# Norm order, rope position, table loads and the queue of the attention-output loads in an attention and projection kernel

## What was changed

VectorE runs each ramp tile's norm ahead of the next tile's statistics for all tiles, and the ropes of a tile after the next tile's norm and statistics. SyncE issues the tables after the eighth tile has landed, and no longer the four large loads of attention outputs, which ScalarE's queue issues, on semaphores of their own. The first weight difference is formed ahead of the last output copy. Functions that only moved are left out.

```diff
@@ semaphores
+        a0_ld = {n: sem(f"a0_ld_{n}") for n in ("11", "12", "22", "21")}
@@ sync_program
-            sp.wait_ge(x_ld[1], 16)
+            sp.wait_ge(x_ld[7], 16)
             sp.dma_start(out=COS, in_=cos_in.ap()).then_inc(s_tab, 16)
...
-                elif ev == ("q", H - 1, 0, 7):
-                    sp.wait_ge(r_pe, ROPE_IDX["q", H - 1, 0] + 1)
-                    sp.wait_ge(at_st[0], 16 * 28)
-                    at_load("11", 0, 0, 14, 0)
-                    at_load("12", 1, 0, 14, 0)
-                elif ev == ("q", H - 1, 1, 7):
-                    sp.wait_ge(r_pe, ROPE_IDX["q", H - 1, 1] + 1)
-                    sp.wait_ge(at_st[1], 16 * 28)
-                    at_load("22", 2, 0, 14, 1)
-                    at_load("21", 3, 0, 14, 1)
@@ tensor_program
-            pe.wait_ge(ot_dv, NP)
...
             def gate(hs, blk):
-                pe.wait_ge(a_ld["22" if blk else "11"], 32 + 16 * hs)
-                pe.wait_ge(a_ld["21" if blk else "12"], 32 + 16 * hs)
+                pe.wait_ge(a_ld["22" if blk else "11"], 16 + 16 * hs)
+                pe.wait_ge(a_ld["21" if blk else "12"], 16 + 16 * hs)
@@ scalar_program
+            def at_load(n, unit, i):
+                ac.dma_start(out=FA[unit][:, 0:14, :],
+                             in_=s_at.ap()[i, int(n[1]) - 1, :, 0:14, :]).then_inc(a0_ld[n], 16)
...
                     if ev[3] == 7:
                         r_copy(ROPE_IDX["q", ev[1], ev[2]])
+                    if ev == ("q", H - 1, 0, 7):
+                        ac.wait_ge(at_st[0], 16 * 28)
+                        at_load("11", 0, 0)
+                        at_load("12", 1, 0)
+                    elif ev == ("q", H - 1, 1, 7):
+                        ac.wait_ge(at_st[1], 16 * 28)
+                        at_load("22", 2, 1)
+                        at_load("21", 3, 1)
@@ vector_program
+            late = []
+
+            def late_ropes():
+                while late:
+                    ev = late.pop(0)
+                    if ev[0] == "k":
+                        if ev[1] == 0:
+                            v.wait_ge(s_tab, 16 * 5)
+                        k_rope(ev[1])
+                    else:
+                        q_rope(ev[1], ev[2])
+
             x_stats(0)
             x_norm(0)
             x_stats(1)
             for ev in RAMP:
                 if ev[0] == "t" and ev[3] == 0:
                     r = 4 * ev[1] + ev[2]
-                    if r < 4:
+                    if r + 1 < NX:
                         x_norm(r + 1)
                     if r + 2 < NX:
                         x_stats(r + 2)
-                    if r >= 4 and r + 1 < NX:
-                        x_norm(r + 1)
-                elif ev[0] == "k" and ev[2] == 7:
-                    if ev[1] == 0:
-                        v.wait_ge(s_tab, 16 * 5)
-                    k_rope(ev[1])
-                elif ev[0] == "q" and ev[3] == 7:
-                    q_rope(ev[1], ev[2])
+                    late_ropes()
+                elif ev[0] in ("k", "q") and ev[-1] == 7:
+                    late.append(ev)
+            late_ropes()
...
             def a_form(hs, code):
-                need = 32 + 16 * hs
+                need = 16 + 16 * hs
...
                 elif code == 2:
+                    if hs == 0:
+                        v.wait_ge(a0_ld["22"], 16)
+                        v.wait_ge(a0_ld["21"], 16)
...
                     if ev == ("q", H - 1, 3, 7):
-                        v.wait_ge(a_ld["11"], 16)
-                        v.wait_ge(a_ld["12"], 16)
+                        v.wait_ge(a0_ld["11"], 16)
+                        v.wait_ge(a0_ld["12"], 16)
...
                 elif ev[0] == "t":
                     g = ev[1]
+                    if g == NP - 1:
+                        v.wait_ge(pv_pe, 4 * NP)
+                        b_form(0, 3)
                     v.wait_ge(t_pe, g + 1)
...
-            v.wait_ge(pv_pe, 4 * NP)
-            b_form(0, 3)
             for C in range(NCP):
```

More of the change, by code:

```diff
@@ L1080, in vector_program, with b_form @@
                         x_stats(r + 2)
-                    if r >= 4 and r + 1 < NX:
-                        x_norm(r + 1)
-                elif ev[0] == "k" and ev[2] == 7:
-                    if ev[1] == 0:
-                        v.wait_ge(s_tab, 16 * 5)
-                    k_rope(ev[1])
-                elif ev[0] == "q" and ev[3] == 7:
-                    q_rope(ev[1], ev[2])
+                    late_ropes()
+                elif ev[0] in ("k", "q") and ev[-1] == 7:
+                    late.append(ev)
+            late_ropes()
+            def b_form(C, code):
+                r = BR[C]
+                v.drain()
+                s22, s12, s11, s21 = BS[r["s22"]], BS[r["s12"]], BS[r["s11"]], BS[r["s21"]]
+                if code == 3:
+                    v.wait_ge(b_ld["s22"], 16 * (C + 1))
+                    v.wait_ge(b_ld["s12"], 16 * (C + 1))
+                    if C >= 1:
+                        v.wait_ge(c_pe, done(C - 1, 4))
+                    op = v.tensor_tensor(BS[r["t"]], s12, s22, op=OP.subtract)
+                elif code == 1:
+                    v.wait_ge(b_ld["s11"], 16 * (C + 1))
+                    if C < NCP - 1:
+                        v.wait_ge(c_pe, done(C, 1))
+                    op = v.tensor_tensor(BS[b_slot(C, 1)], s11, s22, op=OP.add)
+                elif code == 7:
+                    v.wait_ge(b_ld["s21"], 16 * (C + 1))
+                    v.wait_ge(c_pe, done(C, 0))
+                    op = v.tensor_tensor(s22, s21, s22, op=OP.add)
+                elif code == 4:
+                    op = v.tensor_tensor(s21, s21, s11, op=OP.subtract)
+                else:
+                    op = v.tensor_tensor(s12, s12, s11, op=OP.add)
+                op.then_inc(bf_dv, 1)
             def a_form(hs, code):
@@ L1187, in group_scale @@
                 v.drain()
[L1189 to L1212, removed]
             def evac(C, p):
```

## The program it belongs to

```python
x = x + layernorm(attn(layernorm(x)))
x = x + layernorm(ffn(layernorm(x)))

def attn(x):
    Q = x @ Wq.T            # 32 heads
    K = x @ Wk.T; V = x @ Wv.T      # one shared head of 128
    Qr = Q * cos + rotate_half(Q) * sin
    Kr = K * cos + rotate_half(K) * sin
    for each window of 512 keys, every 256:
        a = sigmoid(Qw @ Kw.T * SCALE); a = a / a.sum(-1)
        out = blend of the two windows' a @ Vw, by a linear alpha
    return out @ Wo.T

def ffn(x):
    gate = softmax(x @ W_gate.T); thr = sigmoid(x @ W_thr + b_thr) / 8
    w = where(gate >= thr, gate - thr, 0); w = w / w.sum(-1)
    return x @ W_base.T + b_base + 2 * moe(x, w, A_w, B_w)   # 8 experts, rank 16
```

## Baseline

| | us |
|---|---|
| median of 3 executions | 3235.66 |
| lowest, highest | 3229.51, 3338.97 |
| the profiled execution | 3228.16 |
| its span on the core shown (core 5) | 3226.4 |
| TensorE busy (matmul) | 3068.3 (95%) |
| VectorE busy | 2195.5 (68%) |
| ScalarE busy | 1152.6 (36%) |
| TensorE idle before L629 (tile transposes), waiting for VectorE's norm | 71.9 in 14 waits, longest 21.0 |
| TensorE idle before L722 (output transposes), waiting for VectorE's copy | 32.8 in 6 waits, longest 10.9 |
| start of the eighth tile's statistics (tile 7, counted from 0) | 76.61 |

### One profiled run, no edit

How to read it: one execution, slowest core, us unless ns; L and a number is a source line. 1 busy time by engine, 2 the same in 40 slices (tenths; PEclk the granted TensorE clock), 3 DMA queues, 4 the chain that set the end, 5 groups by cost and what they waited for, 6 DMA issues and landing times.

```text
span 3226.4 us, 70543 instructions; the slowest of 8 cores (3208.6 to 3226.4 us)
## 1 busy us (share of the span) xinstructions
PE 3068.3 (95%) x25840; PEld 2306.9 (72%) x25840; DVE 2195.5 (68%) x4871; ACT 1152.6 (36%) x1870; POOL 139.7 (4%) x271
## 2 busy tenths in 40 slices
PE   3899999999999999997999999999999999999995
PEld 2565555555555555555888888889989999988883
DVE  6755666766666666657555587767687776876775
ACT  2445665665556666652000003332123331000004
POOL 1000000000000000000000000000000000011100
PEclk7999999999999999998999999999999999999998
DMA  9919778668866676694333465656555657467688
GB/s 167 163 21 120 105 107 117 109 106 114 124 106 106 103 123 107 105 125 172 120 102 97 146 222 182 213 193 221 201 192 189 215 200 235 156 181 230 196 261 324
DMA packets 121760, 506.32 MB, mean 157 GB/s; under 512 B 14544, under 2 KB 66768, under 8 KB 84944
## 3 DMA queue, kind: packets, MB, share of 16 engines
q0 software_dynamic: 30512, 246.65, 40.5%
q1 hardware_dynamic: 90912, 255.16, 24.1%
HBM read 529.09 MB, written 203.50 MB: 227 GB/s over the span
## 4 chain that ended last, share of the span: by engine, by line
PE 83%; DMA 6%; DVE 5%; DVEq 2%; issue 1%; another core or an unknown queue 1%; ACT 1%; SPq 0%; POOL 0%; ACTq 0%; POOLq 0%
PE pb L795 44%; PE pb L606 25%; PE pb L710 5%; DMA s_at<-WREG 4%; PE pb L694 3%; DMA BIG<-xin 1%; DVE stx L1022 1%; PE pb L769 1%; PE pb L722 1%; PE pb L688 1%; PE pb L690 1%; DMA XREG<-s_y 1%; PE pb L819 1%; PE pb L801 1%
## 5 line engine op out<-in xcount | busy, mean ns | idle before, releaser
L795 PE MATMUL pb<-WREG,BIG 128*128 128x256 bf16 x12160 | 1371.9, 273 | 13.3 <-DVE WREG L1203 6.9
L795 PEld LDWEIGHTS pb<-WREG,BIG 128*128 128x128 bf16 x12160 | 1190.7, 98 | 154.5 <-issue 14.5
L606 PE MATMUL pb<-BIG,WREG 128*128 128x512 bf16 x4256 | 1086.8, 380 | 0.5 <-ACT BIG L879 0.5
L606 PEld LDWEIGHTS pb<-BIG,WREG 128*128 128x128 bf16 x4256 | 396.8, 98 | 338.3 <-issue 5.2
L913 ACT ACTIVATE WREG<-pb 128x512 bf16<-128x512 f32 x704 | 414.7, 599 | 297.2 <-PE pb L694 245.4
L936 ACT COPY XREG<-pb 128x512 f32<-128x512 f32 x158 | 90.2, 586 | 788.5 <-PE pb L795 421.7
L710 PEld LDWEIGHTS pb<-XREG,WREG 128*128 128x128 bf16 x3072 | 220.6, 98 | 112.8 <-issue 2.9
L923 ACT COPY XREG<-pb 128x387 f32<-128x387 f32 x512 | 246.9, 482 | 149.5 <-PE pb L710 147.1
L710 PE MATMUL pb<-XREG,WREG 128*128 128x129 bf16 x3072 | 263.7, 221 | 0.8 <-ACT WREG L913 0.5
L795 PE MATMUL pb<-BIG 128*128 128x256 bf16 x2112 | 239.9, 273 | 0.0
L795 PEld LDWEIGHTS pb<-BIG 128*128 128x128 bf16 x2112 | 206.4, 98 | 23.6
(11 more groups left out here) (165 smaller groups left out, 2688.2 us busy)
## 6 DMA issues: line engine op xcount, KB each, us to landing
WREG<-s_w SPq DMA_DIRECT2D x96, 1024.0 KB, 6.7
WREG<-wq POOLq DMA_DIRECT2D x32, 1024.0 KB, 12.0
s_w<-wo POOLq DMA_DIRECT2D x32, 1024.0 KB, 24.9
s_w<-wb POOLq DMA_DIRECT2D x32, 1024.0 KB, 22.0
BIG<-s_w SPq DMA_DIRECT2D x32, 1024.0 KB, 7.0
BIG<-xin POOLq DMA_DIRECT2D x20, 1024.0 KB, 60.6
s_x<-xin POOLq DMA_DIRECT2D x16, 1024.0 KB, 32.0
s_at<-WREG SPq DMA_DIRECT2D x128, 128.0 KB, 12.0
```

What stands on the lines that cost most here:

```text
L606: mm = pe.matmul(bank[:], lhs[:, kt * 128:kt * 128 + 128], BT[:, x0:x0 + 4, kt * 128:kt * 128 + 128], start=(kt == 0), stop=(kt == KT - 1))
L795: mm = pe.matmul(out, stationary(hs, unit, k, tt), b[:, 256 * k:256 * k + 256], start=(k == 0), stop=(k == 15 and not moe))
```

## Timing with the edit

Change in run time: +0.22%.

| | before | after |
|---|---|---|
| median | 3235.56 us (21 executions) | 3243.33 us (21 executions) |
| lowest | 3223.88 us | 3232.22 us |
| ratio after to before | | 1.0022, 95% interval 1.0012 to 1.0031 |
| the profiled execution | 3228.16 us | 3232.22 us |
| its span on the slowest core | 3226.4 us (core 5) | 3230.2 us (core 3) |

A forecast was written before the change was run, and what follows sets the result against it. TensorE was taken as nearly continuous except for waits in the ramp and at the junction. Ramp 4 us, junction net 10 us and weight difference 1 us sum to 15 us off 3231: 3217 us, 8 in 10 between 3203 and 3231.

The forecast's parts named there:

- 4 us of ramp: Ramp: small waits of about 5 us go while tile 8 starts near 110 us, as today; 4 us saved.
- the junction of attention and projection: Attention to output projection: loads in their own queue free the stores, net 10 us, plus 1 us from the weight difference.
- The ramp's small waits: Ramp, TensorE's waits from 1.35 us before tile 10 up to the twentieth tile: about 5 us together should go.
- The table hold: Ramp: VectorE waits for all five tables before the first rope, to about 108 us; tile 8 starts near 110 us.
- The order of norms: Ramp: with the norm first and the ropes later, small TensorE waits, about 5 us together, should go.
- The case named for a slower end: Whole kernel: tables land some 10 us later than estimated and junction gives back nearly all its gain, about 3240 us.
- The first weight difference ahead of the last copy: Junction: forming the first weight difference before the last copy gains 1 us.

## Looking back

### Why the prediction was wrong

The forecast was a kernel 15 us faster, 3217 us with a range to 3231; measured was a kernel 0.22% slower (interval 0.12% to 0.31%), some 7 us. The main cause of what was measured: the tables, issued only after the eighth tile, hold VectorE at its first rope until the last small table has landed, and that gives back all that the new order of norms wins. With the tables back at their old place the changed kernel ran at 0.9955 of the kernel before, and with only the three small tables moved ahead at 0.9949; the first score product of full width then came at 236.0 and 232.5 us, where it comes at 250.8 us in the changed kernel.

The forecast had this hold in its sum, a little too short. Its 15 us were 4 us of ramp and 11 us from the junction of attention and projection, and the step that failed is the junction: it came out 4 us longer. That the changed kernel with its tables early gains just about the 15 us forecast is chance, as there they come from the order of norms and not from the junction.

- The ramp's small waits, forecast to go: right. After tile 8 TensorE waits no more, which gives 5.4 us.
- The table hold: right in kind, short in size. The eighth tile was to land near 68 us and did at 68.8. VectorE was to be held to about 108 us and tile 8 to start near 110; it was held to 111.0 us and tile 8 started at 115.05, against 108.89 before. The forecast counted the last table's 40.4 us from the tile's landing, but that table left 2.9 us behind the first; and 4.0 us of ropes and norm came between the hold's end and tile 8, where it had 2. The ramp was to be 4 us shorter; its end came 0.9 us later, as a mean over the cores.
- The order of norms, weighed only by its small waits: that misses most of its worth. Without the hold, norms first are worth 17 us: on one chip the first score product of full width came at 252.7 us with the ramp of the kernel before, at 235.6 and 236.0 us with norms first and tables early, and at 253.4 us with norms first and tables late. Most of the 17 us are won by tile 8. In the kernel before its statistics were done at 93.0 us, but its norm stood behind the next tile's statistics, and these waited for that tile's load until 101.0 us; tile 8 started at 108.89 us, and with norms first and tables early at 98.99. VectorE's timeline of the kernel before:

```profile
92.68 0.37 DVE L1029 BATCH_NORM_AGGREGATE mvx<-stx 128x2 f32<-128x48 f32 x1
...
101.00 4.85 DVE L1022 BATCH_NORM_STATS2 stx<-BIG 128x6 f32<-128x512 bf16 x8 [5.98 <-DMA BIG<-xin]
...
107.29 1.35 DVE L1039 TENSOR_SCALAR BIG<-BIG,rnx 128x4096 bf16<-128x4096 bf16 x1
```

- The junction, forecast 11 us shorter: this is the step that failed. It said that in a queue of their own the large loads no longer hold up the stores, so that waits of 13.11 and 4.71 us go. They grew: 27.2 us in all against 19.2, and the stretch from the loads' issue to the projection's second product grew from 103.6 us to 107.8 (means of the cores that set the time, the four with the longest spans). With nothing but the queue changed in the kernel before, the waits were 25.9 to 29.5 us and the stretch 105.8 to 110.7 us; with the queue taken back in the kernel with tables early, 18.9 to 20.1 us and 102.0 to 103.3 us.
- Why the step was wrong could for the longest wait be read in the trace of before. The copy that waited 13.11 us reuses the buffer of four groups earlier, whose store was issued at 1389.4 us, and the first large load only at 1401.1 us. SyncE's queue in the kernel before, where x2 stands for two stores, the second at 1399.4 us, and for two loads; then a piece of the chain of waits in the middle of the attention stage (start, length, what):

```profile
1389.40 10.36 SPq L382 DMA_DIRECT2D s_at<-WREG  x2
1401.12 0.88 SPq L369 DMA_DIRECT2D BIG<-s_at  x2
```

```profile
517.00 46.16 DMA s_at<-WREG
```

- A store issued ahead of the loads in the same queue isn't queued behind them. This one took 51.6 us all the same, while the DMA engines were 97% busy (1390 to 1441 us); and in the middle of the attention stage, beside GpSimd's casting transfers and with no large load of attention outputs about, one store took 46 us. That wait belongs to the shared engines, not to the order in SyncE's queue. Only the store behind the wait of 4.71 us was issued after the first two loads, and it landed at 1462.3 us, just behind the second of them (1461.9 us); there the order may count, but no run shows a gain from freeing it.
- What the third queue changed: the stores issued ahead of the loads took 58.9 and 63.3 us where they had taken 51.6 and 50.6, and GpSimd's last five 1 MB transfers beside them landed on average 11.6 to 12.3 us apart where it had been 8.8 to 9.3 us (on the cores that set the time; with the queue alone changed 11.2 to 12.1 us). That the loads from a third queue now take their turns beside the stores and GpSimd's transfers, where in SyncE's queue they stood behind the stores, agrees with this; no run watches the turns themselves. The Trainium skill (DMA: Bandwidth & Descriptors, section "Queues, rings and completion order") says that each DMA engine goes round between the queues that have work, a packet at a time; by that rule a third busy queue lengthens the stores' round, and the 8 us more agree with it. The Trainium skill (the same page, section "Rules for kernel authors") adds that spreading transfers over issuing engines for bandwidth doesn't help, which the loads' 57.5 us against 57.7 bear out.
- The case named for a slower end, 3240 us with tables landing 10 us later and the junction's gain given back, is near what came (1.0022 times 3231 is 3238 us), but not by its sum: the tables landed only 3 us later than estimated, and the junction gave back more than its gain.
- The first weight difference ahead of the last copy: forecast 1 us, measured 1.3 us (TensorE's wait for it 1.94 us against 3.27).

What stays open: the 7 us. In the traces the spans of the four cores that set the time are only 2.4 us longer on average (3227.7 us against 3225.3): 4.2 us come on at the junction (the 1.3 us gained on the weight difference already taken off), 4.2 us go again behind it (1716.1 us against 1720.3), and 2.3 us come on in the attention stage ahead of the loads (1152.5 us against 1150.2). No run gives a reason for the last two. The queue alone on the kernel before ran at 0.9990 (0.9971 to 1.0010), and the two kernels with early tables differ by 0.9955 against 0.9939 with intervals that overlap. On the other four cores the waits for stores grew too (14.2 to 14.7 us before, 19.9 to 20.3 after) and the stretch did not. So the longer waits at the junction are shown and their share in the time isn't. Shown is that the junction gained nothing, and that the change would be 15 us ahead but for the tables.

### What to carry to other kernels

Before a load is put later, find its first consumer in that engine's program and what stands behind it: here a rope that nobody was in a hurry for carried the next tile's norm with it. Let a wait count only what its reader reads: with three small tables, 17.5 KB together, behind two large ones on one semaphore, the attention stage's first score product of full width came at 251.6 us, with the three ahead at 232.5 us. When a store looks held up by loads in its queue, compare issue times first: if it was issued ahead of them, another queue won't free it, and beside busy DMA engines a further queue may slow it (here from 51.6 to 58.9 us).

### What the runs showed of the hardware

In this kernel a small transfer behind others costs about as much as one large transfer of the busy queue beside it. In the ramp (engines 95 to 100% busy, over 90% with GpSimd's queue) tables of 1, 16 and 0.5 KB landed 6.4, 6.4 and 6.3 us after one another, in step with GpSimd's 1 MB loads: the tables at 98.1, 104.5 and 110.8 us, the loads at 98.0, 104.4 and 110.9. The last landed 39.0 us after its issue. Issued near the start instead, the 1 KB one landed after 2.6 us and the last after 17.6. At the junction of the kernel before, two stores of 128 KB landed at 1441.0 and 1450.0 us, 0.2 us behind two of GpSimd's 1 MB transfers (1440.8 and 1449.8 us).
